# Reading routed rows back chunk by chunk: counts of landed tiles worked out on chip, two summed chunks moved to GpSimd, writes from two queues

**Profile.** The page is one execution under the profiler, slowest core; times in us unless marked ns, Lnnn a source line. Parts: engine busy times, 40 slices in busy tenths (PEclk is TensorE's granted clock), DMA queues, the critical chain, the costliest instruction groups (busy, mean ns, idle before and its releaser), DMA issues. The chain is left out here.

```text
span 406.2 us, 12220 instructions
## 1 busy us (share of the span) xinstructions
PE 354.6 (87%) x3111; PEld 319.6 (79%) x3111; DVE 313.1 (77%) x1194; ACT 253.0 (62%) x705; POOL 247.8 (61%) x566
## 2 busy tenths in 40 slices
PE   1879999999999999999999886999999999999100
PEld 1657888888888888888887786899999999999100
DVE  7558778988888888888899697877777777787064
ACT  1237687676877768777776554576776776776100
POOL 7011025877777777777777887866676666666300
PEclk9969999999999999999999998999999999999755
DMA  5365600101000000000001213322222222221398
GB/s 147 98 179 143 188 0 2 31 31 31 15 15 29 29 29 15 15 29 29 29 16 36 62 65 103 105 87 78 73 75 75 70 75 74 76 70 48 98 310 239
DMA packets 39236, 29.63 MB, mean 73 GB/s; under 512 B 4679, under 2 KB 35778, under 8 KB 39202
## 3 DMA queue, kind: packets, MB, share of 16 engines
q1 hardware_dynamic: 28434, 16.60, 15.3%
q0 software_dynamic: 4352, 9.45, 6.5%
q10 hardware_dynamic: 6416, 3.20, 2.7%
HBM read 16.50 MB, written 12.73 MB: 72 GB/s over the span
## 5 line engine op out<-in xcount | busy, mean ns | idle before, releaser
L641 POOL DMA_INDIRECT y_dram<-heads_out,place x72 | 74.2, 1030 | 22.6 <-issue 16.1
L620 POOL DMA_INDIRECT slots_dram<-rows,row_id x64 | 63.5, 993 | 19.5 <-issue 19.5
L784 ACT ACTIVATE k_prime<-ps_out,b_T 128x128 f32<-128x128 f32 x108 | 31.8, 366 | 20.5 <-PE ps_out L1481 20.5
L784 ACT ACTIVATE k_prime<-ps_q,b_T 128x128 f32<-128x128 f32 x108 | 31.8, 366 | 17.4 <-PE ps_q L1481 17.2
L1491 PE MATMUL ps_oy<-w_tile,k_prime 128*128 128x128 f32 x288 | 39.1, 280 | 2.4 <-issue 2.4
L1491 PE MATMUL ps_vc<-w_tile,k_prime 128*128 128x128 f32 x288 | 38.3, 276 | 1.7 <-ACT k_prime L784 1.3
L1481 PE MATMUL ps_out<-sT,w_tile 128*128 128x128 f32 x288 | 38.1, 275 | 0.1
L1491 PEld LDWEIGHTS ps_oy<-w_tile,k_prime 128*128 128x128 f32 x288 | 35.9, 196 | 2.8 <-issue 2.8
L586 POOL TENSOR_TENSOR rstd<-moments,ln_eps 128x2 f32<-128x2 f32 x32 | 6.5, 204 | 50.6 <-DVE moments L887 50.5
L1231 DVE COPY w_tile<-w_all 128x640 f32 x72 | 36.2, 503 | 1.4
L1491 PEld LDWEIGHTS ps_vc<-w_tile,k_prime 128*128 128x128 f32 x288 | 35.0, 192 | 2.3 <-ACT k_prime L784 1.7
(11 more groups left out here) (245 smaller groups left out, 1005.0 us busy)
## 6 DMA issues: line engine op xcount, KB each, us to landing
qkv_rows<-slots_dram SPq DMA_DIRECT2D x72, 72.0 KB, 1.8
w_all<-in_L_ffn_W SPq DMA_DIRECT2D x1, 2048.0 KB, 16.6
w_all<-in_L_ffn_W SPq DMA_DIRECT2D x8, 256.0 KB, 4.8
y_first<-y_dram SPq DMA_DIRECT2D x8, 256.0 KB, 5.4
y_second<-y_dram SPq DMA_DIRECT2D x8, 256.0 KB, 6.0
out<-y_first ACTq DMA_DIRECT2D x8, 256.0 KB, 5.2
y_dram<-heads_out,place POOLq DMA_INDIRECT x72
slots_dram<-rows,row_id POOLq DMA_INDIRECT x64, 2.3
```

The lines of the kernel that those rows point to most:

```text
L620: nc.gpsimd.indirect_dma_start(slots_dram[:, :], bass.IndirectOffsetOnAxis(row_id[:, place_of(p, a), j, k:k + 1], 0), rows[:, place_of(p, ...
L641: nc.gpsimd.indirect_dma_start(y_dram[:, :], bass.IndirectOffsetOnAxis(place[:, a, :], 0), y[:, a, :], None).then_inc(s_placed[a], 16)
L784: last = nc.scalar.activation(hT[:, a % 2, c, :], ps_up[a % 2][0][:, c * P:c * P + P], ACT.Relu, bias=b1_T[:, bass.ds(experts[0] * FC + c, ...
```

**Starting point.**

- median of 3 runs: 409.5 us (409.03 to 411.21)
- the profiled execution: its time, its span: 407.93 us, 406.2 us
- TensorE busy: 354.6 us, 87% of the span
- VectorE / ScalarE / GpSimd busy: 77% / 62% / 61%
- mean granted TensorE clock: 0.956
- data moved over HBM: 16.50 MB read, 12.73 MB written

**Computes.**

```python
h = tok_ref(x, ...)                                  # 16 x 256 tokens, 128 features
h = h + attn_ref(layernorm(h), ...)
h = h + ffn_ref(layernorm(h), ...)

def ffn_ref(x, Wg, bg, W1, b1, W2, b2):              # 8 experts, FF 512
    gates = softmax(einsum('btd,de->bte', x, Wg) + bg)
    vals, idx = top_k(gates, 2)
    vals = vals / (sum(vals) + 0.01)
    w = sum(one_hot(idx, 8) * vals[..., None], axis=-2).reshape(-1, 8)
    h = relu(einsum('nd,edf->enf', xf, W1) + b1[:, None, :])
    y = einsum('enf,efd->end', h, W2) + b2[:, None, :]
    return einsum('ne,end->nd', w, y)
```

**Change tried.** The tokens of a chunk all have their results in tiles up to some last one, since rows are sorted by expert and within it by token. The new code keeps, after every second sequence, how many rows each expert has (`see`); when the later tiles are known, `final_tiles` works out from that, for each of the eight chunks, the last tile that holds one of its rows, and from it the value that each of the six semaphores `s_placed` must have reached. SyncE loads these six values into registers for each chunk, waits for the six semaphores, and issues the chunk's two reads. GpSimd sums the chunks 2 and 5 once its own scatters have been issued, VectorE the other six. ScalarE's queue writes the even chunks and SyncE's the odd ones, each chunk with its own semaphore.

```diff
+        CHUNKS = TILES // 4
+        seen = sb("seen", [1, CHUNKS, E])
...
+        final_at = sb("final_at", [1, CHUNKS, RING], i32)
...
-        Y_TILES = 4
+        Y_TILES = TILES // CHUNKS
+        POOL_CHUNKS = (2, 5)
...
-        s_tot = sem("total_ready")
+        s_final_at = sem("final_tiles_known")
+        s_tot = [sem(f"total_ready{c}") for c in range(TILES // Y_TILES)]
...
+        def out_chunk(eng, c):
+            eng.wait_ge(s_tot[c], 1)
+            eng.dma_start(out.rearrange("b s d -> (b s) d")[c * Y_TILES * P:(c + 1) * Y_TILES * P, :].rearrange("(j p) d -> p j d", p=P),
+                          y_first[:, c * Y_TILES:c * Y_TILES + Y_TILES, :]).then_inc(s_out, 16)
...
         def _(sp):
...
-            for a in range(RING):
-                sp.wait_ge(s_placed[a], 16 * FTILES // RING)
+            sp.wait_ge(s_final_at, 1)
             for c in range(TILES // Y_TILES):
                 at = c * Y_TILES * P
+                counts = [sp.value_load(final_at[0:1, c, a:a + 1], min_val=16, max_val=16 * FTILES // RING)
+                          for a in range(RING)]
+                for a in range(RING):
+                    sp.wait_ge(s_placed[a], counts[a])
+                sp.wait_ge(s_final_at, 1)
                 for k, dst in enumerate((y_first, y_second)):
                     sp.dma_start(dst[:, c * Y_TILES:c * Y_TILES + Y_TILES, :],
                                  y_dram[k * B * S + at:k * B * S + at + Y_TILES * P, :]
                                  .rearrange("(j p) d -> p j d", p=P)).then_inc(s_back[c], 16)
+            for c in range(1, TILES // Y_TILES, 2):
+                out_chunk(sp, c)
...
         def _(pool):
...
             slot_tiles(pool, place_y, step, RING)
+            pool.wait_ge(s_h2, TILES)
+            for c in POOL_CHUNKS:
+                at = slice(c * Y_TILES, c * Y_TILES + Y_TILES)
+                pool.wait_ge(s_back[c], 16 * TOP)
+                step.done(nc.gpsimd.tensor_tensor(y_first[:, at, :], y_first[:, at, :], y_second[:, at, :], ALU.add))
+                nc.gpsimd.tensor_tensor(y_first[:, at, :], y_first[:, at, :], h[:, at, :], ALU.add).then_inc(s_tot[c], 1)
...
         def _(act):
...
-            for c in range(TILES // Y_TILES):
-                act.wait_ge(s_tot, c + 1)
-                act.dma_start(out.rearrange("b s d -> (b s) d")[c * Y_TILES * P:(c + 1) * Y_TILES * P, :]
-                              .rearrange("(j p) d -> p j d", p=P),
-                              y_first[:, c * Y_TILES:c * Y_TILES + Y_TILES, :]).then_inc(s_out, 16)
+            for c in range(0, TILES // Y_TILES, 2):
+                out_chunk(act, c)
...
         def _(dve):
...
+            def see(p, chunk):
+                dve.wait_ge(s_rankr, p + 1)
+                step.add(nc.vector.tensor_copy(seen[:, span(chunk, 1), :].rearrange("p o e -> p (o e)"), next_row[0:1, :]))
...
+            def final_tiles():
+                step.done(nc.vector.tensor_tensor(before_e[:, :], tiles_to[0:1, :], rows_used[0:1, :], ALU.subtract))
+                step.add(nc.vector.tensor_tensor(before_e[:, :], before_e[:, :], taken[0:1, :], ALU.subtract))
+                step.done(nc.vector.tensor_tensor(last_of[:, :, :], seen[:, :, :],
+                                                  expert_at[0:1, None, 0:E].to_broadcast([1, CHUNKS, E]), ALU.subtract))
...
+                nc.vector.tensor_scalar(final_at[:, :, :], final_six[:, :, :], 16.0, None, ALU.mult)\
+                    .then_inc(s_final_at, 1)
...
             later_words()
+            early.run(1)
+            final_tiles()
             early.rest()
             slot_tiles(dve, slot_tile, groups=group_experts)
             for c in range(TILES // Y_TILES):
+                if c in POOL_CHUNKS:
+                    continue
                 at = slice(c * Y_TILES, c * Y_TILES + Y_TILES)
                 dve.wait_ge(s_back[c], 16 * TOP)
                 step.done(nc.vector.tensor_tensor(y_first[:, at, :], y_first[:, at, :], y_second[:, at, :], ALU.add))
-                nc.vector.tensor_tensor(y_first[:, at, :], y_first[:, at, :], h[:, at, :], ALU.add).then_inc(s_tot, 1)
+                nc.vector.tensor_tensor(y_first[:, at, :], y_first[:, at, :], h[:, at, :], ALU.add).then_inc(s_tot[c], 1)
```

More of the change, by code:

```diff
@@ L323, in lm_tower_kernel @@
         pad_at = sb("pad_at", [P, E], i32)
+        CHUNKS = TILES // 4
+        seen = sb("seen", [1, CHUNKS, E])
+        seen_up = sb("seen_up", [1, CHUNKS, E], i32)
+        before_e = sb("before_e", [1, E])
+        last_of = sb("last_of", [1, CHUNKS, E])
+        final_f = sb("final_f", [1, CHUNKS])
+        ring_at = sb("ring_at", [1, RING])
+        final_by = sb("final_by", [1, CHUNKS, RING])
+        final_six = sb("final_six", [1, CHUNKS, RING], i32)
+        final_at = sb("final_at", [1, CHUNKS, RING], i32)
         spent = qkv_rows[:, :, :].rearrange("p a c -> p (a c)")
@@ L555, in _ @@
                 nc.gpsimd.memset(digit[:, r:r + 1], float(E ** r))
+            nc.gpsimd.iota(ring_at[:, :], [[-1, RING]], base=EARLY + RING - 1, channel_multiplier=0,
+                           allow_small_or_imprecise_dtypes=True)
             step.done(nc.gpsimd.memset(before[:, :], 1.0))
@@ L1018, in even, with odd @@
                     divide(t, 0)
-            def odd(p, a):
+            def odd(p, a, half):
                 t = 2 * p + 1
@@ L1046, in odd @@
                     dve.wait_ge(s_lgr, p - 1)
+                if a == 0 and live(p - 3):
+                    see(p - 3, half - 2)
                 if more:
@@ L1095, in ranks @@
                 give_rows(p, a)
+                if p % 2:
+                    see(p, p // 2)
             def gates(p):
@@ L1191, in later_words @@
                 words_of(EARLY // RING - 1, FTILES // RING)
+            def final_tiles():
[3 more added lines that the diff above has]
+                                                  expert_at[0:1, None, 0:E].to_broadcast([1, CHUNKS, E]), ALU.subtract))
+                step.done(nc.vector.tensor_scalar(seen_up[:, :, :], last_of[:, :, :], float(P - 1), None, ALU.add))
+                step.done(nc.vector.tensor_scalar(seen_up[:, :, :], seen_up[:, :, :], P.bit_length() - 1, None,
+                                                  ALU.logical_shift_right))
+                step.done(nc.vector.tensor_tensor(last_of[:, :, :], seen_up[:, :, :],
+                                                  before_e[:, None, :].to_broadcast([1, CHUNKS, E]), ALU.add))
+                step.done(nc.vector.tensor_reduce(final_f[:, :], last_of[:, :, :], AX.X, ALU.max))
+                step.done(nc.vector.tensor_tensor(final_by[:, :, :], ring_at[:, None, :].to_broadcast([1, CHUNKS, RING]),
+                                                  final_f[:, :, None].to_broadcast([1, CHUNKS, RING]), ALU.add))
+                step.done(nc.vector.tensor_scalar(final_six[:, :, :], final_by[:, :, :], float((1 << 16) // RING + 1), None,
+                                                  ALU.mult))
+                step.done(nc.vector.tensor_scalar(final_six[:, :, :], final_six[:, :, :], 16, None, ALU.logical_shift_right))
+                nc.vector.tensor_scalar(final_at[:, :, :], final_six[:, :, :], 16.0, None, ALU.mult)\
+                    .then_inc(s_final_at, 1)
             def sequence(p, a, half):
@@ L1200, in sequence @@
                     early_words()
-                odd(p, a)
+                odd(p, a, half)
                 if isinstance(p, int) and p == L1:
@@ L1207, in _ @@
             dve.wait_ge(s_const, 1)
-            sequences(dve, step, sequence, 30)
+            sequences(dve, step, sequence, 31)
             dve.wait_ge(s_groups, 1)
```

**Predicted.** The prediction took the tail to bound the kernel, with SyncE's in-order register loads delaying the reads: 409.5 us before + 6.7 for the later last read + 1 for the counting = 417 us, 8 times in 10 between 409 and 421.

**After the run.** The edit cost 1.8% of the run time.

The kernel with the change takes 417.4 us (median of 9 runs, 414.83 to 417.94) against 409.5 us before (10 runs, 408.8 to 411.72): 1.0178 times as long, 95% interval 1.0153 to 1.0203. The profiled execution took 416.33 us with a span of 414.6 us.

A forecast was written before the change was run, and what follows sets the result against it.

The forecast's parts named there:

- SyncE is free for the reads: SyncE's queue: occupied with slot rows until 365.8 us, the earliest start for the reads.
- the counting: VectorE, among the early tiles: eleven small dependent instructions that work out the counts, estimated at 1 us.
- one chunk: six loads, waits, two issues: SyncE, per chunk: six loads 3.7 us, two issues of about 0.5 us, seven waits 0.3 us together; 5.0 us.
- issue of the last read has ended: SyncE: last read issued at about 406 us, before at 396.1; the 1 us for VectorE's counts was added separately.
- last read lands: Tail, idle DMA engines: 2.9 us from issue to sum, so landing at about 408.7 instead of 402.0, 6.7 us later.
- last sum and write: Kernel's end: two additions and the write stay as they were, 402.00 to the span's end at 406.2 us.
- early reads are worth nothing while their issue is slow: Tail: reads can overlap the last tiles, but SyncE's slow issue makes the last one land 6.7 us later.
- six loads in a list of their own run one behind the other: SyncE, before each chunk's reads: register loads 0.62 us apart, as elsewhere in the kernel; six are 3.7 us.
- The rival that would have made the kernel faster: SyncE: six loads overlap to 1.2 us, a chunk takes 2.5, last read issued at 386, about 398 us; faster 0.17.
- the eight rounds: SyncE's loads, waits and read issues for all eight chunks: 5.0 us a chunk, 40 us for eight.

**Why the prediction was right.**

The forecast was 417 us; 417.4 us were measured, against 409.5 before. The main cause of the slowdown is that SyncE, which works in order, issues the reads between register loads: 48 of them, 0.55 us each, 26 us in all, on the path that sets the end. With constants in place of the loads the kernel took 402.1 us instead of 417.4; with the loads done twice it took 443.5, 26.1 us more. Taking the loads out gave back 15.3 us and not 26, because other things then set the pace: the landing of the tiles at first (2.3 us), the transfers themselves, and at the end a DRAIN instruction of GpSimd (2.7 us).

Point by point, in the span of one profiled execution:

| step | forecast | measured |
|---|---|---|
| SyncE is free for the reads | 365.8 + 1 us for the counting | 369.2 |
| one chunk: six loads, waits, two issues | 5.0 us | 4.8 us on average (369.2 to 407.4 for eight) |
| issue of the last read has ended | 407 | 407.4 |
| last read lands | 2.9 us later | 3.0 us later (410.4) |
| last sum and write | 4.2 us | 4.2 us (414.6) |

- That early reads are worth nothing while their issue is slow was the right step. Without the loads they are worth 10.8 us: 402.1 us, against 412.9 with constants that wait for all 72 tiles. The reads before were bound by the DMA engines (292 GB/s, share 1.02 between 382 and 402 us); with the change they are bound by their issue (150 GB/s, share 0.50 between 376 and 406). SyncE is free at nearly the same moment in both, 365.8 and 369.2 us, but eight rounds of 4.8 us (38.2 us) are longer than the wait for the last tile and the sixteen issues together (30.3 us, until 396.1).
- That six loads in a list of their own run one behind the other, as they do elsewhere in the kernel (0.62 us apart), held: 0.55 us apart here. The Trainium skill ("DMA: Bandwidth & Descriptors", section "Latency and other measured facts") gives a floor of about 600 ns for a tensor_load and says that the compiler unrolls such loads fourfold to amortize it. The spacing of 0.55 us lies a little under that floor and the load itself, 0.27 us, well under it; six loads in a list still cost 0.55 us each, and no run here shows an unrolled list that costs less.
- The rival that would have made the kernel faster, loads that overlap to 2.5 us a chunk and about 398 us in all, did not occur. Nor did two others that came up afterwards, that the landing of the tiles or the DMA engines shared with the last scatters hold the reads: with the loads gone, SyncE waits 2.3 us for tiles before the first pair of reads, and then issues a pair every 1.8 us on average, where the change issues one every 4.8.
- Two terms were mis-sized and nearly cancel, so that the sum came within 0.4 us is in part luck. SyncE was free 2.4 us later than the forecast had it (369.2 against 366.8), and the eight rounds took 38.2 us instead of 40, because the loads were sized by the wider spacing of 0.62 us. The counting on VectorE was estimated at 1 us; leaving it out of the kernel with constant counts brought 2.8 us (402.1 against 399.3). Its eleven instructions run from 259.97 to 262.41 us, but not all of that is exposed: from the first to the last transpose of a tile the four kernels with the counting take 147.2 to 147.8 us and the two without it 146.2. More of it is there at the first transpose, 0.6 to 1.1 us later with the counting than with constants and no counting; that the eight copies of running counts during the attention cause this was not tried.
- Without the counting the tile stage still began and ended 1.8 us later than in the kernel before. Of this 0.8 us are there at the first transpose of the attention (22.6 against 21.8 us); what makes it was not tried.
- With every chunk waiting for all 72 tiles, and no loads, the kernel took 412.9 us, 2.7 us above the kernel before in the same series (410.2). The counting alone costs about as much, so the two write queues and GpSimd's two chunks together bring nothing that can be measured here.

**What to carry to other kernels.**

A queue that works in order pays for every register load before the transfer behind it, unless it would have waited anyway: on SyncE here, count loads times 0.55 us between two issues, and compare that with the time of the transfers (3.3 us of loads against some 1.7 us for 512 KB at the 300 GB/s of the tail). Numbers that decide a wait are better loaded while the queue is idle, or not more often than they differ; for these inputs six values would have served for all eight chunks. No run tried either with real loads; the 402.1 us with constants show about what is to be gained with these counts. And a count "up to the last tile that holds a row" should leave out experts that have no rows, or an empty expert behind the others makes every chunk wait for all filled tiles.

**What the runs showed of the hardware.**

- GpSimd's DRAIN at the program's end is 8.9 to 9.5 us long and in each of the six traces ends 7.6 to 7.7 us after the end of GpSimd's last instruction, be that a scatter or a sum. In the kernel before it ended at 388.2 us and with the change at 411.0, both times hidden. With constants it sets the end: GpSimd's last sum ended at 392.5 (390.93 + 1.59), the drain at 400.1, 2.7 us after ScalarE had seen the last write land. Work given to GpSimd late in a kernel can cost more than its own time.
- While VectorE and GpSimd summed at the same time, in the kernel with constants, both were slower in most additions:

```profile
388.10 1.64 DVE L1339 TENSOR_TENSOR y_first<-y_first,h 128x512 f32<-128x512 f32 x1
389.15 1.71 POOL L690 TENSOR_TENSOR y_first<-y_first,y_second 128x512 f32<-128x512 f32 x1
...
391.44 1.64 DVE L1339 TENSOR_TENSOR y_first<-y_first,h 128x512 f32<-128x512 f32 x1
```

  The same additions take 0.69 us on VectorE and 1.25 to 1.26 us on GpSimd when the other is quiet. GpSimd's first addition there kept its 1.27 us while VectorE's beside it (385.99 us) took 2.07.
- A register load of SyncE is 0.27 us in the trace, but 48 of them were 0.55 us apart, with a median register operation of 0.147 us and an assertion of 0.018 us behind each; the slowest took 1.0 us.
